# The opening stage of a transformer tower rearranged, and expert rows gathered seven tiles ahead instead of six

**Profile.** How to read it: one execution, slowest core, us unless ns; L and a number is a source line. 1 busy time by engine, 2 the same in 40 slices (tenths; PEclk the granted TensorE clock), 3 DMA queues, 4 the chain that set the end, 5 groups by cost and what they waited for, 6 DMA issues and landing times. The chain is left out here.

```text
span 1486.2 us, 29613 instructions
## 1 busy us (share of the span) xinstructions
PE 1142.4 (77%) x9889; PEld 630.0 (42%) x9937; DVE 900.0 (61%) x1851; ACT 746.8 (50%) x1204; POOL 399.8 (27%) x536
## 2 busy tenths in 40 slices
PE   2266878888788888888787633999996489977896
PEld 1122434444344444444344212444442366655564
DVE  5644555766657667576535255756756667765675
ACT  1223547466474666647545322434332277765674
POOL 4054201213212132221310211001100155555553
PEclk9566999999999999999989756999998599999999
DMA  4052132532415335053430224335433267646663
GB/s 149 28 144 69 43 103 58 148 110 68 136 53 149 107 81 157 18 173 84 124 106 22 74 96 136 116 115 199 145 117 115 88 201 222 215 149 190 202 214 116
DMA packets 84892, 179.88 MB, mean 121 GB/s; under 512 B 11489, under 2 KB 34273, under 8 KB 81764
## 3 DMA queue, kind: packets, MB, share of 16 engines
q1 hardware_dynamic: 66260, 117.84, 26.0%
q0 software_dynamic: 18576, 61.33, 13.1%
HBM read 110.57 MB, written 71.63 MB: 123 GB/s over the span
## 5 line engine op out<-in xcount | busy, mean ns | idle before, releaser
L631 ACT ACTIVATE pT<-ps_s,escale 128x1024 f32<-128x1024 f32 (+3 forms) x256 | 203.9, 797 | 170.3 <-PE ps_s L1025 169.5
L829 DVE TENSOR_REDUCE mx<-ps_s 128x2 f32<-128x256 f32 (+3 forms) x256 | 209.5, 818 | 128.3 <-PE ps_s L997 125.7
L995 PE MATMUL ps_s<-big 96*128 96x384 f16 (+3 forms) x512 | 133.5, 312 | 60.8 <-DVE mx L829 39.3
L1023 PE MATMUL ps_s<-big 101*128 101x256 f16 (+3 forms) x512 | 134.8, 315 | 43.6 <-DMA big<-mT 22.1
L466 POOL TENSOR_TENSOR parts<-qk,parts 128x512 f16<-128x512 f32 x64 | 74.1, 1158 | 230.4 <-ACT parts L591 230.4
L1832 DVE COPY big<-f_ew 128x1024 int32 (+1 forms) x156 | 109.5, 702 | 39.3 <-issue 24.9
L1981 PE MATMUL f_ps<-f_xgT,big 128*128 128x128 f16 x1872 | 121.6, 223 | 6.1 <-ACT f_xgT L1533 6.1
L1993 PE MATMUL f_ps<-big,f_gp 128*128 128x512 f16 x468 | 114.9, 382 | 0.9 <-DVE f_gp L1838 0.9
L1981 PEld LDWEIGHTS f_ps<-f_xgT,big 128*128 128x128 f16 x1872 | 112.0, 100 | 6.7 <-issue 6.4
L1025 PE MATMUL ps_s<-maskb,identb 128*128 128x128 bf16 x512 | 106.1, 226 | 0.0
L995 PEld LDWEIGHTS ps_s<-big 96*128 96x128 f16 x512 | 50.9, 101 | 129.8 <-DVE mx L829 71.1
(11 more groups left out here) (280 smaller groups left out, 2105.4 us busy)
## 6 DMA issues: line engine op xcount, KB each, us to landing
big<-qk_rows SPq DMA_DIRECT2D x96, 256.0 KB, 5.3
qk_rows<-parts SPq DMA_DIRECT2D x64, 256.0 KB, 5.6
token_rows<-f_ring SPq DMA_DIRECT2D x8, 1088.0 KB, 5.3
h_rows<-h SPq DMA_DIRECT2D x8, 1024.0 KB, 4.4
wstage<-h_rows SPq DMA_DIRECT2D x8, 1024.0 KB, 8.0
h_rows<-wstage SPq DMA_DIRECT2D x32, 256.0 KB, 4.3
token_rows<-x2p SPq DMA_DIRECT2D x32, 256.0 KB, 2.1
f_ring<-token_rows SPq DMA_DIRECT2D x8, 1024.0 KB, 6.9
```

Of the source, the lines that this page charges most:

```text
L631: nc.scalar.activation(pT[:, k % 2, 2 * q:2 * q + 2, 0:w], ps_s2[:, :, 0:w], ACT.Exp, scale=escale[:, 0:1]).then_inc(p_ready[0], 1)
L829: nc.vector.tensor_reduce(mx[:, g % 2, i, 2 * q:2 * q + 2], ps_s1[:, :, 0:(i + 1) * P], axis=AX, op=ALU.max).then_inc(s1_read[0], 1)
L995: nc.tensor.matmul(ps_s1[:, e, 0:(i + 1) * P], QS[0:KPARTS, g, j, i * P:(i + 1) * P], KS[0:KPARTS, g, j, 0:(i + 1) * P], start=True, stop= ...
L1023: nc.tensor.matmul(ps_s2[:, e, 0:w], KS[0:KPARTS + MROWS, g, j, s * P:(s + 1) * P], QS[0:KPARTS + MROWS, g, j, s * P:N], start=True, stop= ...
```

**Old kernel.**

| what | value |
|---|---|
| median of 3 runs | 1493.7 us |
| the profiled execution's own time | 1488.09 us |
| its span | 1486.2 us |
| busy over the span | TensorE 77%, VectorE 61%, ScalarE 50%, GpSimd 27% |
| chain that ended last, DMA of full gathered rows | 7% of the span |
| 20 to 60 us, VectorE busy | 9.34, 9.69, 9.54, 9.72 us of each 10 |
| 50 to 100 us, granted TensorE clock | 0.50 |
| 1250 to 1300 us | TensorE busy 45.72 of 50 us, 14 gathers and 14 scatters, DMA share of the software queue 70.0% |
| there, from issue to landing, median | gather 4.3 us, scatter 2.9 us |
| 1400 to 1450 us | TensorE busy 45.03 of 50 us |

**Task.**

```python
# x: 8 sequences of 512 token ids; everything float32
h = tok(x)                           # [8, 512, 512]
h = h + attn(layernorm(h))
h = h + ffn(layernorm(h))

# tok: e = emb_table[ids] * sqrt(128) + positions, transposed to [8, 128, 512]
#      c = causal convolution of e (3 taps, 128 channels) + bias
#      each of e and c is followed by spos^T @ softmax(its rows over 128 channels): 4 x 128 rows
# attn: 16 heads of 32, causal; weights rounded to -1, 0, 1 times a scale (the mean of |w|),
#       activations to 8 bits by row: xq @ wqkv, softmax(q k^T / sqrt(32)) v, then xq @ wproj
# ffn: top 2 of 8 experts (512 -> 256 -> 512, exact gelu), weighted by softmax of their
#      logits, plus a shared network 512 -> 512 -> 512
```

**Modification.** The embedding ids get a semaphore of their own, and the first 8 gathers are issued once they are in. The other 24 move into the first sequence, two in each of 12 half steps. ScalarE does the first pass of the rounding of the weights, which VectorE did; VectorE's last pass reads and writes bf16. In the opening the transposes, the row of scales and the Q and K products go to seven banks in turn, which nothing else uses yet. The tokens of sequence 1 start 8 half steps earlier against the maxima, and the second half of Q and K is fetched from DRAM 11 half steps earlier. `AHEAD` becomes 7.

```diff
+        ids_loaded = sem("ids_loaded")
         loaded = sem("loaded")
+        w_scaled = sem("w_scaled")
         w_loaded = sem("w_loaded")
...
         LEAD = 6
+        EARLY = 8
+        START_BANKS = (ps_o[:, :], ps_den[:, :], ps_b[:, :], ps_s1[:, 0, :], ps_s1[:, 1, :], ps_s2[:, 0, :], ps_s2[:, 1, :],
+                       ps_o[:, :], ps_den[:, :], ps_b[:, :], ps_s2[:, 0, :])
+        START_DRAINED = {7: (fT_ready, 1), 8: (fT_ready, 2), 9: (abc_ready, 1), 10: (qk32_ready, 3)}
+        def q_bank(b, u):
+            return START_BANKS[u] if at_start(b) else ps_f[:, :]
...
                 q_at(0, hs)
-            for hs in range(32):
-                tokens_at(1, hs)
+                if hs + EARLY < 32:
+                    tokens_at(1, hs + EARLY)
                 k = hs - 20
...
-            for dst, src in ((idx[:, :], ids), (ident[:, :], ident_in), (maskf[:, 0, :], mask_in),
+            sp.dma_start(idx[:, :], ids).then_inc(ids_loaded, 16)
+            for dst, src in ((ident[:, :], ident_in), (maskf[:, 0, :], mask_in),
                              (maskf[:, 1, :], maskT_in),
...
                     spread(b, 1)
-                if hs == 31:
+                if hs == (20 if at_start(b) else 31):
                     stack(b, 1)
...
             pool.wait_ge(consts_set, 4)
-            nc.gpsimd.memset(KS[KPARTS:P, :, :, :], MUNIT).then_inc(consts_set, 1)
+            nc.gpsimd.memset(head_of[:, :, :], 0.0).then_inc(consts_set, 1)
             pool.wait_ge(consts_set, 5)
-            nc.gpsimd.memset(head_of[:, :, :], 0.0).then_inc(consts_set, 1)
-            pool.wait_ge(consts_set, 6)
             for g in range(G):
                 nc.gpsimd.memset(head_of[:, g, g:g + 1], 1.0).then_inc(consts_set, 1)
-            pool.wait_ge(loaded, 16 * 9)
...
+            pool.wait_ge(ids_loaded, 16)
             embed(range(NT), gathered[0])
             embed(range(NT, 2 * NT), gathered[1])
+            pool.wait_ge(consts_set, 5 + G)
+            nc.gpsimd.memset(KS[KPARTS:P, :, :, :], MUNIT).then_inc(consts_set, 1)
+            pool.wait_ge(consts_set, 6 + G)
...
             def v_at(b, hs):
-                pass
+                if at_start(b) and hs < (B - 2) * NT // 2:
+                    embed(range(2 * NT + 2 * hs, 2 * NT + 2 * hs + 2), gathered[2])
...
                     parts_of(b, hs - 8)
-                if hs == 31 and at_start(b):
-                    embed(range(2 * NT, B * NT), gathered[2])
...
             start_at_one(act, "act")
-            act.wait_ge(consts_set, 6 + G)
-            act.wait_ge(loaded, 16 * 9)
+            act.wait_ge(consts_set, 5 + G)
+            act.wait_ge(loaded, 16 * 8)
             def prepare(hs):
-                pass
+                if hs in range(22, 22 + 2 * KT):
+                    k, t = (hs - 22) // 2, hs % 2
+                    if hs == 22:
+                        act.wait_ge(w_step, 4)
+                    w = wstage[:, k, (slice(0, 3 * C), slice(3 * C, 4 * C))[t]]
+                    nc.scalar.activation(w, w, ACT.Copy, bias=ROUND, scale=winv[:, t:t + 1]).then_inc(w_scaled, 1)
...
                     until(act, q_full, b, Q_IT + hs - 5 + 1)
-                    integers_out(fr, hs - 5, ps_f, fT_ready)
+                    integers_out(fr, hs - 5, q_bank(b, Q_IT + hs - 5), fT_ready)
                 if hs == 7:
                     until(act, q_full, b, Q_ABC + 1)
-                    nc.scalar.copy(abc[:, :], ps_f[:, :]).then_inc(abc_ready[0], 1)
+                    nc.scalar.copy(abc[:, :], q_bank(b, Q_ABC)).then_inc(abc_ready[0], 1)
...
                     w = wstage[:, k, cols[t]]
-                    wlink(nc.vector.tensor_scalar(w, w, winv[:, t:t + 1], ROUND, ALU.mult, ALU.add))
-                    wlink(nc.vector.tensor_scalar(w, w, ROUND, 1.0, ALU.subtract, ALU.min))
-                    nc.vector.tensor_scalar(wq[:, k, cols[t]], w, -1.0, None, ALU.max).then_inc(w_ready, 1)
-            dve.wait_ge(consts_set, 6 + G)
+                    dve.wait_ge(w_scaled, hs - 22 + 1)
+                    wlink(nc.vector.tensor_scalar(wq[:, k, cols[t]], w, ROUND, 1.0, ALU.subtract, ALU.min))
+                    nc.vector.tensor_scalar(wq[:, k, cols[t]], wq[:, k, cols[t]], -1.0, None, ALU.max).then_inc(w_ready, 1)
+            dve.wait_ge(consts_set, 5 + G)
...
                         until(dve, parts_ready, b, n - 1)
-                    nc.vector.tensor_tensor(qk32[:, n % 2, :], ps_f[:, :], abc[:, :],
+                    nc.vector.tensor_tensor(qk32[:, n % 2, :], q_bank(b, Q_QK + n), abc[:, :],
                                             ALU.mult).then_inc(qk32_ready[0], 1)
...
                 u = hs - 5
-                if u:
+                bank = q_bank(b, u)
+                if at_start(b):
+                    if u == 0:
+                        until(pe, h_ready, b, NT)
+                    if u == Q_QK:
+                        until(pe, fT_ready, b, 2)
+                    if u in START_DRAINED:
+                        until(pe, START_DRAINED[u][0], b, START_DRAINED[u][1])
+                elif u:
                     until(pe, Q_DRAINED[u - 1][0], b, Q_DRAINED[u - 1][1])
-                elif at_start(b):
-                    until(pe, h_ready, b, NT)
                 else:
...
                 if u < Q_ABC:
-                    last = turn_integers(b, fr, u, ps_f, fi_ready)
+                    last = turn_integers(b, fr, u, bank, fi_ready)
                 elif u == Q_ABC:
...
                     for r in range(NT):
-                        last = nc.tensor.matmul(ps_f[:, r * P:(r + 1) * P], ones[:, :], diag[:, r, :],
+                        last = nc.tensor.matmul(bank[:, r * P:(r + 1) * P], ones[:, :], diag[:, r, :],
                                                 start=True, stop=True)
...
                     for k in range(KT):
-                        last = nc.tensor.matmul(ps_f[:, :], wq[:, k, w * C + g * P:w * C + (g + 1) * P],
+                        last = nc.tensor.matmul(bank, wq[:, k, w * C + g * P:w * C + (g + 1) * P],
                                                 fr.xqT[:, k, :], start=(k == 0), stop=(k == KT - 1))
...
                     until(pe, mT_ready, b, g)
+                else:
+                    until(pe, qk32_ready, b, 2 * G)
+                    pe.wait_ge(consts_set, 6 + G)
                 until(pe, mm_ready, b, g + 1)
...
     FULL, REST = TILES // RING, TILES % RING
-    AHEAD = 6
+    AHEAD = RING - 1
     OUTSIDE = 2.0 ** 8
```

**Outcome.** Change in run time: -3.1%.

| | before | after |
|---|---|---|
| median, 4 runs each | 1494.27 us | 1448.54 us |
| lowest to highest | 1492.65 to 1495.57 | 1444.5 to 1448.99 |
| span of the profiled execution | 1486.2 us | 1442.6 us |

The ratio is 0.9688, with a 95% interval of 0.9668 to 0.9709: 45.7 us less by the medians, inside the range that was forecast. Two points of the traces split the 43.6 us that lie between the spans: the first copy of the negated maxima (`mT`), which the first scores wait for, and the first transposes of the expert stage.

What follows compares the result with a forecast made beforehand. The prediction took both changed stages, expert stage and opening, to be bound by waits, not by one full engine. Its terms summed as 1493.7 - 27 - 20 = 1446.7 us; predicted 1447, range 1436 to 1462.

Steps and rivals of the forecast that it cites:

- Expert tiles as a ring of gather, step and scatter: Expert stage: scatter, gather and landing take 10.7 us over three tile steps; over four, 2.7 us each, below TensorE's 3.08.
- The predicted 27 us: Expert stage: about 60 steady tiles save 0.49 us each, 29 us, less contention and the longer turn: 27.
- a longer turn between the halves: Expert stage: a sixth half-row gather lengthens the turn; with contention it lowers the gain from 29 to 27 us.
- The store lands after 2.9 us, before the gather asks: Expert stage: the slot's store, issued one step earlier, lands after 2.9 us, before the gather asks for it.
- Eight us from VectorE's weight passes: Opening, 21 to 60 us: VectorE loses the scaling, 6 us, and about 2 from the clip that reads bf16.
- Eight to ten us from seven banks: Opening: eight Q and K products at TensorE's 1.7 to 1.9 us save 6 to 7; transposes ahead save 2 to 3.
- Terms added where a later path decides: Opening: savings from weight passes, products, transposes and moved gathers, set against later maxima, were taken as 20 us in all.
- the 3.69 us that VectorE waited: Opening: 24 late gathers hold GpSimd to 126 us, VectorE waits 3.69 us for its power; moved, they hold nobody.
- the total of 20 us: Opening: its whole predicted gain, 20 us, taken off 1493.7 us beside the expert stage's 27.

**Why the prediction was right in its total, and where its steps were not.**

The main cause of the 45.7 us is the expert stage: seven gathers ahead instead of six, with the opening as before, took the kernel from 1494.1 to 1470.4 us, and in the traces the stage fell from 309.4 to 281.3 us. The rest is the opening, where the first copy of the negated maxima came 20.9 us earlier (129.58 to 108.67).

**Expert tiles as a ring of gather, step and scatter: right.** The prediction read 3.57 us a tile as 10.7 us spread over three steps, and said that over four it falls below TensorE's 3.08. (There are three steps at six ahead because TensorE, in one step, transposes tile n + 3 and finishes tile n, whose scatter releases the gather of tile n + 6.) With seven ahead most full tiles start 3.08 us apart. With five ahead the kernel took 1690.0 us, each second tile waited 4 us for its gather, and from the end of a step to the next transposes that waited it was 7.4 us, as at six ahead (10.7 - 3.08 = 7.6), with DMA queues only 39% busy. So latency in a ring set the tile, not throughput. The predicted 27 us stand against 28 to 30 in the traces of the stage. What it had taken off for a longer turn between the halves was not lost: five steps there took 29.6 us for 31.8.

**"The store lands after 2.9 us, before the gather asks": wrong.** With seven ahead the store lands after 4.1 us and the gather into its slot waits for it, up to 1.86 us; GpSimd idles 43.0 us ahead of the gathers for 25.8 before. The slack of four steps (12.3 us against 10.7) takes up nearly all of it: 12 tiles wait 0.15 to 1.10 us. The 2.9 us were read where the store is issued ahead of a gather. It now follows one by 0.30 us, because GpSimd, held by the wait, comes late to it; where it went ahead again at full pace, it took 2.9 us. That fits the order as the reason, but no run changed the order alone.

**Eight us from VectorE's weight passes: 4.2.** The work did go: from 35 to 60 us VectorE was busy 24.1 us before and 17.3 after. But it now waits for ScalarE's passes, four times and 4.2 us in all, and the scales came only 4.2 us earlier (60.56 to 56.36). The term counted work removed and not the new wait.

**Eight to ten us from seven banks: right in size, not in what sets the pace.** From the scales to the last pass over a product the opening lost 13.5 - 4.2 = 9.3 us. The prediction had the eight products go at TensorE's own 1.7 to 1.9 us each. Their passes on VectorE do start 1.86 us apart (2.67 before), but a product takes TensorE 1.03 us: from 70 to 80 us its granted clock is 1.00, where it was 0.50. The 1.86 us are VectorE's, which is busy 8.89 of those 10 us with the passes and the tokens of sequence 1 between them. So that number was met by luck. The prediction had these tokens moved only against the maxima. With tokens and maxima in a loop of their own, as in the old opening, the passes came 1.31 us apart and the kernel took 1450.1 us, no different from 1448.5. The first maxima wait for the Q and K that come back from DRAM, and the tokens fill that time.

**Terms added where a later path decides: wrong.** The 24 late gathers were priced by the 3.69 us that VectorE waited, as one term beside the others. They take GpSimd about 30 us (1.26 us each). The power for the scales of sequence 1 and the negated maxima stand behind them on that engine, and VectorE's passes for the maxima stand behind the power. With the whole change and only these gathers put back, the copy was at 129.89 us and the kernel took 1467.8 us for 1448.5, 19.3 more. With seven ahead and only these gathers moved, the copy was at 125.06 us, 4.5 us earlier, and the kernel 6.6 us faster than with seven ahead alone. So the gain was neither the gathers' nor the faster chain's: each hid the other, and the 20.9 us need both. That the total of 20 us was met is luck: along the chain the trace has 4.2 us up to the scales, 9.3 from there to the last product and 7.4 from there to the copy, against terms of 8, 8 to 10 and 3.7. One was too large by about as much as another was too small. The Trainium skill, in "DMA: Bandwidth & Descriptors", section "SWDGE vs HWDGE vs iDMA", says that for DMAs issued from GpSimd a core of that engine computes the descriptors in software; the trace agrees, with GpSimd busy 0.95 us for each gather and the next issued only 0.30 us later.

**What stays open.** Seven ahead alone gives 1.52%, the new opening alone 0.86%, and the whole 3.12%. By the medians 45.7 - 23.7 - 14.6 = 7.4 us are missing, by the ratios 0.74% or 11 us. Counted at seven ahead, the opening is worth 1470.4 - 1448.5 = 21.9 us, close to the 20.9 us of its trace; at six ahead its four runs lay between 1471.1 and 1483.4 us. The expert stage is the same in the traces with either opening (279.8 and 281.3 us at seven ahead, 309.4 and 308.9 at six), and so is the first copy (109.43 and 108.67 us with the new opening). What differs is the stretch between them, where the change touches only the placing of the gathers: 1047.2 us before, 1052.7 after, 1057.4 and 1050.9 with either half alone, 1054.7, 1055.3, 1061.3 and 1047.8 in the other four traces. These differ by more than the missing part and follow neither the opening nor the distance of the gathers. The profiled run of the kernel before, at 1488.1 us, also lay 6 us under its median. How much of what is missing is such spread, and how much an interaction, was not told apart.

**What to carry to other kernels.**

Where each tile waits a little for the same gather, write the ring out: one engine step plus the time from that step's end to the landing of what it released, divided by the number of engine steps from the release to the use (here 10.7 us over three, over four with one gather more ahead, over two with one less). One gather more ahead is worth the difference down to the busiest engine's own step; one less puts the same sum over fewer steps, plus what a slower clock adds. An engine that issues software DMAs is blocked for each of them, so price such a batch by what stands behind it once the other path is shorter, not by the idle time that the trace shows today; two paths of nearly equal length must be shortened together.

**What the runs showed of the hardware.**

Short waits cost more than their length. With five gathers ahead TensorE waited about 4 us for every second tile, and the mean granted clock of the expert stage fell from 0.95 to 0.80. Six products took 2.68 us in a step behind such a wait and 1.46 at full clock, and the same 2964 matmuls of the stage kept TensorE busy 321.8 us for 258.6. The kernel was 196 us slower, where the ring alone, at the full clock's step, makes an estimated 105. The Trainium skill, in "TensorE: Matmul & The Clock Gate", section "Part 1: The HAM clock gate", says that the slow clock is the default and that activity releases it; the trace agrees: after 4.07 us without work TensorE started at 1290.6 us, its clock was 0.50 from 1292 to 1295 us, and with TensorE busy throughout it was 1.00 again from 1295.4 us.

A scatter's landing time went with what was issued just ahead of it. Ahead of a gather it took 2.9 us, at a DMA share of 0.70 (the kernel before) as at 0.71 (the stretch of 19 us in the kernel after), and 2.8 us at 0.40 (five ahead, 1250 to 1300 us); mostly 0.30 us behind a gather it took 4.1 us at 0.76. A gather took 4.3 us at 0.40 and at 0.70, and 4.7 us at 0.76.
